# Mamba-style mixer on eight cores: the state times C on GpSimd, the sum over states on TensorE

## The chip, the cores and the metric

The kernel runs on the 8 cores of one Trainium2 chip, four to a die. Each core works on one sequence of the batch (2048 positions of 1024 channels) with its own copy of the weights; the cores exchange nothing. The metric is the device time of the slowest core in microseconds; lower is better.

## The reference

What is computed for one sequence `x` (2048 x 1024), cut to what matters:

```python
h  = layernorm(x)
x1, z = split(h @ W_in)                       # 2 x 2048 channels
x1 = silu(causal_conv4(x1) + conv_b)
dt_in, B, C = split(x1 @ W_x)                 # 1024, 16, 16 columns
dt = softplus(dt_in @ W_dt + b_dt)
for s in range(16):                           # states; A = -exp(A_log)
    state_s[l] = exp(dt[l]*A[:, s]) * state_s[l-1] + dt[l]*x1[l]*B[l, s]
y  = sum_s(state_s * C[:, s]) + x1            # D is all ones
x  = x + layernorm((y * silu(z)) @ W_out)
x  = x + layernorm(layernorm(x) @ W[idx] + b[idx])   # idx = argmax(logits + gumbel)
```

## The kernel before

Channels lie on the 128 partitions and positions along the row, so that the recurrence over positions is one scan instruction on VectorE. The sequence is cut in two halves of 1024 positions, and the 2048 channels in 16 tiles of 128 (`it`).

The program is a list of operations in one order, written out by the Python loops. `KB.op` records each with what it reads and writes; from that it works out the semaphores that it waits for, on other engines and on its own. Each engine then runs its own operations strictly in that order, DMA issues included (SyncE's queue "SP", GpSimd's queue "POOL"). A matmul that adds to a PSUM bank counts as writing it, so that each matmul of a sum waits for the one before it in the same bank.

The stages of a core, with their lines:

- layernorm of the first half (`emit_p1_lt`), then 32 tiles of the input projection (`emit_p2_ct`, L440), with the convolution on VectorE. Beside each tile run two steps in which the feed-forward weights are mixed by the mask (`_weff_step`: load L321 on POOL into one of two places, two matmuls L328).
- `emit_p3a_half(0)`: B and C (L584) and the dt input (L606), 320 matmuls, and then `rep_unit`, which spreads B and C of one state over all partitions (matmul L548, ScalarE copy L559).
- 16 times for the first half (`it` 0 to 15): `emit_p4`, the scans of 16 states, then `emit_p3b` for the next tile: load of `W_dt` on POOL (L637), loads of x1 and silu(z) on SP (L642, L647), 16 matmuls (L666), softplus on ScalarE (L675 to L691), VectorE's sums (L697) and dt*x1 (L703). Behind it the second half's layernorm (`it` 0 to 7) or four tiles of its input projection (`it` 8 to 15).
- `emit_p3a_half(1)`, and 16 times the same for the second half. Behind `it` 8 to 15 of it stands one early tile each of the output projection (`emit_mix_early`, 32 matmuls L850, evicted by ScalarE at L858).
- the tail, 16 tiles of 128 positions: output projection (L994, for the last eight), layernorms on VectorE (from L945), feed-forward (L1069).

In `emit_p4`, state `s` takes: on ScalarE the decay (L720, two buffers); on VectorE dt*x1*B (L726), the scan into one buffer `HLn` (L733, in the second half L747), in the first half a copy of its last column (L741), the product with C (L755) into one of two leaves `L0n`, `L1n`; and, every second or fourth state, sums of leaves in bf16 and of four states in f32 (L763 to L783). At the tile's end come x1 (L792) and silu(z) (L796), and a store on SP (L800). In `it` 0 of each half, `rep_unit` for state `s + 2` stands behind state `s`. `next_ps` deals out three PSUM banks (psA, psB, psE) in turn.

Of the kernel before, what the change touches and what calls it, by code (L numbers as in the profile page):

```python
# [22 lines left out]
class KB:  # L23
# [12 lines left out]
    def op(self, eng, fn, r=(), w=(), kind="compute", sem=None):  # L36
        deps = set()
        r = [self._norm(s) for s in r]
        w = [self._norm(s) for s in w]
        w = w + [s for s in r if s[0] in self.PSUM_KEYS]  # L40
        r = [s for s in r if s[0] not in self.PSUM_KEYS]
# [147 lines left out]
def build_nc():  # L189
# [26 lines left out]
    kb = KB()  # L216

    with ExitStack() as es:
# [24 lines left out]
        hcol = sb("hcol", [128, 256], F32)  # L243
# [3 lines left out]
        psA = pt("psA", [128, 512], F32)  # L247
        psB = pt("psB", [128, 512], F32)
# [459 lines left out]
        def emit_p4(half, it, lead_reps=False):  # L708
# [6 lines left out]
            YA = ("bigf", T2, T2 + 1024)  # L715
            for s in range(NS):
                sp = s % 2
                DA = ("bigf", T1 + sp * 1024, T1 + (sp + 1) * 1024)
                def f_da(e, it=it, s=s, sp=sp, DTB=DTB):
                    return e.activation(bigf[:, T1 + sp * 1024:T1 + (sp + 1) * 1024],  # L720
                                        bigf[:, DTB:DTB + 1024], AF.Exp,
                                        scale=pa[:, it * 16 + s:it * 16 + s + 1])
                kb.op("scalar", f_da, r=[DTK, ("pa", 0, 256)], w=[DA])
                DBU = ("sm", 6144, 7168)
                def f_dbu(e, s=s, par=par):
                    return e.tensor_mul(sm[:, 6144:7168],  # L726
# [2 lines left out]
                kb.op("vector", f_dbu, r=[DTXL, ("big_a", s * HF, (s + 1) * HF)],  # L729
                      w=[DBU])  # L730
                if half == 0:
                    def f_scan(e, sp=sp):
                        return e.tensor_tensor_scan(  # L733
                            big_b[:, HLn:HLn + 1024],
                            bigf[:, T1 + sp * 1024:T1 + (sp + 1) * 1024],
                            sm[:, 6144:7168],
                            0.0, ALU.mult, ALU.add)
                    kb.op("vector", f_scan, r=[DA, DBU], w=[HK])
                    ic = it * 16 + s
                    def f_hc(e, ic=ic):  # L740
                        return e.tensor_copy(hcol[:, ic:ic + 1],  # L741
                                             big_b[:, HLn + 1023:HLn + 1024])
                    kb.op("vector", f_hc, r=[HK], w=[("hcol", ic, ic + 1)])
                else:
                    ic = it * 16 + s
                    def f_scan(e, sp=sp, ic=ic):
                        return e.tensor_tensor_scan(  # L747
                            big_b[:, HLn:HLn + 1024],
                            bigf[:, T1 + sp * 1024:T1 + (sp + 1) * 1024],
                            sm[:, 6144:7168],  # L750
                            hcol[:, ic:ic + 1], ALU.mult, ALU.add)
                    kb.op("vector", f_scan, r=[DA, DBU, ("hcol", ic, ic + 1)], w=[HK])
                leaf = L0n if s % 2 == 0 else L1n
                def f_ch(e, s=s, leaf=leaf):
                    return e.tensor_mul(big_b[:, leaf:leaf + 1024],  # L755
                                        big_b[:, HLn:HLn + 1024],
                                        big_a[:, 16384 + s * HF:16384 + (s + 1) * HF])
                kb.op("vector", f_ch,
                      r=[HK, ("big_a", 16384 + s * HF, 16384 + (s + 1) * HF)],
                      w=[("big_b", leaf, leaf + 1024)])  # L760
                if s % 4 == 1:
                    def f_pair(e):
                        return e.tensor_add(big_b[:, L2n:L2n + 1024],  # L763
                                            big_b[:, L0n:L0n + 1024],
                                            big_b[:, L1n:L1n + 1024])
                    kb.op("vector", f_pair, r=[LK[0], LK[1]], w=[LK[2]])
                if s % 4 == 3:
                    def f_pair1(e):
                        return e.tensor_add(big_b[:, L0n:L0n + 1024],  # L769
                                            big_b[:, L0n:L0n + 1024],  # L770
                                            big_b[:, L1n:L1n + 1024])
                    kb.op("vector", f_pair1, r=[LK[0], LK[1]], w=[LK[0]])
                    def f_quad(e):
                        return e.tensor_add(big_b[:, L0n:L0n + 1024],  # L774
                                            big_b[:, L2n:L2n + 1024],
                                            big_b[:, L0n:L0n + 1024])
                    kb.op("vector", f_quad, r=[LK[2], LK[0]], w=[LK[0]])
                    if s == 3:
                        kb.op("vector", lambda e: e.tensor_copy(bigf[:, T2:T2 + 1024],
                                                                big_b[:, L0n:L0n + 1024]),  # L780
                              r=[LK[0]], w=[YA])
                    else:
                        kb.op("vector", lambda e: e.tensor_add(bigf[:, T2:T2 + 1024],  # L783
                                                               bigf[:, T2:T2 + 1024],
                                                               big_b[:, L0n:L0n + 1024]),
                              r=[LK[0], YA], w=[YA])
# [3 lines left out]
            YF = ("bigf", T0, T0 + 1024)  # L790
            def f_yf(e, par=par):
                return e.tensor_add(bigf[:, T0:T0 + 1024], bigf[:, T2:T2 + 1024],  # L792
                                    sm[:, (2 + par) * 1024:(3 + par) * 1024])
            kb.op("vector", f_yf, r=[YA, XCL], w=[YF])
            def f_yg(e, par=par):
                return e.tensor_mul(big_b[:, YGn:YGn + 1024], bigf[:, T0:T0 + 1024],  # L796
                                    sm[:, (4 + par) * 1024:(5 + par) * 1024])
            kb.op("vector", f_yg, r=[YF, SZL], w=[("big_b", YGn, YGn + 1024)])
# [375 lines left out]
```

How the kernel before makes its waits and increments, by code:

```python
                def body(eng):  # L155
                    for o in eng_ops:
                        for (s, v) in o["waits"]:
                            eng.wait_ge(sems[s], v)
                        inst = o["fn"](eng)
                        if o["marked"]:
                            s, v, inc = o["token"]
                            inst.then_inc(sems[s], inc)
                    if engname == "sync":
                        for (s, v) in final_waits:
                            eng.wait_ge(sems[s], v)
```

## Time and profile before

| | us |
|---|---|
| median of 3 runs (4691.73 to 4701.43) | 4694.76 |
| span of the profiled execution, slowest core | 4690.0 |
| the same, all cores | 4670.5 to 4690.0 |
| VectorE busy | 2962.5 (63%) |
| TensorE busy | 1718.8 (37%) |
| ScalarE busy | 1085.7 (23%) |
| GpSimd busy | 186.4 (4%) |

The spans of the profile run from the first to the last instruction of a core; the device time has some 5 us around them. A busy share is a mean over stages with different limits: the scans take about two thirds of the span, and TensorE's matmuls most of the rest. TensorE's granted clock is told as a share of 2.4 GHz: 1.00 or 0.50.

### The profile page before, as it was taken

How to read it: one execution, taken by the hardware profiler on the slowest of the kernel's cores; microseconds unless marked ns; L12 is line 12 of the kernel's file. 1: busy time of each engine (PE TensorE's matmuls, PEld its weight loads, DVE VectorE, ACT ScalarE, POOL GpSimd, SP SyncE). 2: the span in 40 equal slices, each digit the busy share in tenths (PEclk: the TensorE clock that was granted, in tenths of full speed). 3: DMA queues.
4: the chain of work that ended last, by engine and by line, in shares of the span. 5: the costliest groups of instructions: out<-in, count | busy, mean ns of one | idle time of the engine just before them, and what ended most of it. 6: DMA issues, size and time to landing. Idle time of an engine off the chain costs nothing.

```text
span 4690.0 us, 21555 instructions; the slowest of 8 cores (4670.5 to 4690.0 us)
## 1 busy us (share of the span) xinstructions
PE 1718.8 (37%) x3396; PEld 350.1 (7%) x3461; DVE 2962.5 (63%) x3227; ACT 1085.7 (23%) x1550; POOL 186.4 (4%) x345
## 2 busy tenths in 40 slices
PE   2775763000101333333367521001224222045455
PEld 0121110000000000000011100000000000011010
DVE  3221017888888777777710388888888888674333
ACT  2121024222222222222200332222232232110000
POOL 0111000000000000000000000001001000000000
PEclk9897555555555555555555555555555555555555
DMA  2665000000000111111110011001001000210000
GB/s 59 114 118 99 0 2 16 14 14 25 20 11 11 27 27 27 27 27 27 27 59 0 12 20 27 14 18 27 14 16 32 16 9 18 85 63 27 18 26 19
DMA packets 70421, 142.42 MB, mean 30 GB/s; under 512 B 10030, under 2 KB 10158, under 8 KB 70166
## 3 DMA queue, kind: packets, MB, share of 16 engines
q0 software_dynamic: 33968, 63.23, 8.2%
q1 hardware_dynamic: 36326, 77.82, 4.9%
q8 instruction: 40, 0.66, 0.1%
q14 instruction: 87, 0.71, 0.1%
HBM read 151.80 MB, written 37.75 MB: 40 GB/s over the span
## 4 chain that ended last, share of the span: by engine, by line
DVE 54%; PE 21%; issue 11%; DMA 6%; ACT 5%; DVEq 1%; SPq 1%; POOL 0%; ACTq 0%; POOLq 0%
DVE big_b L747 12%; DVE big_b L733 12%; DVE big_b L755 6%; DVE sm L726 6%; DMA sm<-d_sz 3%; DVE bigf L783 2%; PE psA L606 2%; PE psE L606 2%; PE psB L440 2%; PE psA L440 2%; PE psB L606 2%; PE psE L440 2%; DVE big_b L769 2%; DVE big_b L774 2%; PE psA L994 2%
## 5 line engine op out<-in xcount | busy, mean ns | idle before, releaser
L720 ACT ACTIVATE bigf<-bigf,pa 128x1024 f32<-128x1024 f32 x512 | 584.5, 1148 | 1634.8 <-DVE big_b L747 802.7
L733 DVE TENSOR_TENSOR_SCAN big_b<-bigf,sm 128x1024 bf16<-128x1024 f32 x256 | 586.6, 2292 | 146.6 <-ACT bigf L720 106.5
L747 DVE TENSOR_TENSOR_SCAN big_b<-bigf,hcol,sm 128x1024 bf16<-128x1024 f32 x256 | 601.8, 2351 | 64.5 <-DVE sm L726 42.2
L697 DVE TENSOR_TENSOR bigf<-bigf 128x512 f32<-128x512 f32 x64 | 41.4, 686 | 539.3 <-ACT bigf L691 539.3
L755 DVE TENSOR_TENSOR big_b<-big_b,big_a 128x1024 bf16<-128x1024 bf16 x512 | 351.9, 687 | 27.9 <-DVE big_b L747 1.6
L726 DVE TENSOR_TENSOR sm<-sm,big_a 128x1024 bf16<-128x1024 bf16 x512 | 350.9, 685 | 1.9 <-ACT big_a L559 0.2
L440 PE MATMUL psB<-arena,big_b 128*128 128x512 bf16 x335 | 168.1, 502 | 229.7 <-ACT bigf L680 106.5
L440 PE MATMUL psA<-arena,big_b 128*128 128x512 bf16 x329 | 162.5, 494 | 231.4 <-ACT bigf L680 158.0
L440 PE MATMUL psE<-arena,big_b 128*128 128x512 bf16 x336 | 168.3, 501 | 167.9 <-ACT bigf L680 106.5
L410 PE MATMUL psT<-big_b 128*128 128x128 bf16 x32 | 8.5, 266 | 599.3 <-DVE big_b L403 590.9
L666 PE MATMUL psE<-arena,big_b 128*128 128x512 bf16 x166 | 97.6, 588 | 341.9 <-ACT bigf L680 318.9
L945 DVE TENSOR_REDUCE statn<-bigf 128x1 f32<-128x1024 f32 x48 | 58.5, 1219 | 241.5 <-ACT bigf L1001 238.2
L666 PE MATMUL psB<-arena,big_b 128*128 128x512 bf16 x174 | 102.2, 588 | 281.0 <-ACT bigf L680 256.2
L666 PE MATMUL psA<-arena,big_b 128*128 128x512 bf16 x163 | 95.7, 587 | 282.2 <-ACT bigf L680 256.7
L472 DVE COPY tails<-convh 128x3 f32<-128x3 f32 x16 | 4.0, 251 | 223.4 <-ACT convh L450 223.4
L482 DVE SCALAR_TENSOR_TENSOR convh<-convh,wcol 128x1024 f32<-128x1024 f32 x96 | 123.4, 1285 | 10.4 <-DVE convh L482 0.5
L783 DVE TENSOR_TENSOR bigf<-bigf,big_b 128x1024 f32<-128x1024 f32 x96 | 117.6, 1225 | 10.0
L703 DVE TENSOR_TENSOR sm<-bigf,sm 128x1024 bf16<-128x1024 f32 x32 | 39.2, 1225 | 120.0 <-DMA sm<-d_sz 119.7
L606 PE MATMUL psE<-big_a,big_b 128*128 128x512 bf16 x170 | 99.8, 587 | 28.1 <-PE psE L606 4.4
L606 PE MATMUL psA<-big_a,big_b 128*128 128x512 bf16 x170 | 99.8, 587 | 28.1 <-PE psA L606 4.4
L850 PE MATMUL psC<-big_b,arena 128*128 128x512 bf16 x123 | 72.2, 587 | 83.5 <-ACT big_b L858 62.7
L606 PE MATMUL psB<-big_a,big_b 128*128 128x512 bf16 x160 | 93.9, 587 | 22.4
(178 smaller groups left out, 2480.5 us busy)
## 6 DMA issues: line engine op xcount, KB each, us to landing
big_b<-w_in POOLq DMA_DIRECT2D x64, 256.0 KB, 4.2
sm<-ffn_w POOLq DMA_DIRECT2D x64, 256.0 KB, 5.9
convh<-x SPq DMA_DIRECT2D x16, 512.0 KB, 3.5
big_b<-w_dt POOLq DMA_DIRECT2D x32, 256.0 KB, 4.2
sm<-d_xconv SPq DMA_DIRECT2D x32, 256.0 KB, 3.4
sm<-d_sz SPq DMA_DIRECT2D x32, 256.0 KB, 4.1
d_yg<-big_b SPq DMA_DIRECT2D x32, 256.0 KB, 2.5
bigf<-x SPq DMA_DIRECT2D x16, 512.0 KB, 4.3
```

The costliest lines, as they stand in the source:

```text
L440: return e.matmul(ps[:, 0:512], big_b[:, rbase + lane * 1024 + dt_ * 128:rbase + lane * 1024 + dt_ * 128 + 128], arena[:, dt_ * 1024 + lc2 ...
L482: return e.scalar_tensor_tensor(convh[:, 1027:1027 + 1024], convh[:, k:k + 1024], wcol[:, ct * 4 + k:ct * 4 + k + 1], convh[:, 1027:1027 + ...
L606: return e.matmul(ps[:, 0:512], big_b[:, ct * 1056 + dp * 128:ct * 1056 + dp * 128 + 128], big_a[:, ct * 1024 + lc2 * 512:ct * 1024 + lc2 ...
L666: return e.matmul(ps[:, 0:512], big_b[:, WDTn + par * 1024 + dp * 128:WDTn + par * 1024 + dp * 128 + 128], arena[:, base_h + dp * 1024 + l ...
L720: return e.activation(bigf[:, T1 + sp * 1024:T1 + (sp + 1) * 1024], bigf[:, DTB:DTB + 1024], AF.Exp, scale=pa[:, it * 16 + s:it * 16 + s + 1])
L726: return e.tensor_mul(sm[:, 6144:7168], sm[:, par * 1024:(par + 1) * 1024], big_a[:, s * HF:(s + 1) * HF])
L733: return e.tensor_tensor_scan(big_b[:, HLn:HLn + 1024], bigf[:, T1 + sp * 1024:T1 + (sp + 1) * 1024], sm[:, 6144:7168], 0.0, ALU.mult, ALU ...
L747: return e.tensor_tensor_scan(big_b[:, HLn:HLn + 1024], bigf[:, T1 + sp * 1024:T1 + (sp + 1) * 1024], sm[:, 6144:7168], hcol[:, ic:ic + 1] ...
L755: return e.tensor_mul(big_b[:, leaf:leaf + 1024], big_b[:, HLn:HLn + 1024], big_a[:, 16384 + s * HF:16384 + (s + 1) * HF])
L769: return e.tensor_add(big_b[:, L0n:L0n + 1024], big_b[:, L0n:L0n + 1024], big_b[:, L1n:L1n + 1024])
L774: return e.tensor_add(big_b[:, L0n:L0n + 1024], big_b[:, L2n:L2n + 1024], big_b[:, L0n:L0n + 1024])
L783: kb.op("vector", lambda e: e.tensor_add(bigf[:, T2:T2 + 1024], bigf[:, T2:T2 + 1024], big_b[:, L0n:L0n + 1024]), r=[LK[0], YA], w=[YA])
```

## The change

Four things are changed. In `KB.op`, a tensor operation no longer waits for another tensor operation. `next_ps` deals out two banks, psA and psB. In `emit_p4` the scan writes `HLn` and `L2n` in turn, the product with C is an operation of GpSimd, and the sums of leaves on VectorE are gone: for each state two matmuls with the identity add its leaf to psE and psV, two more add x1 at the end, and VectorE multiplies the banks with silu(z) in two halves.

```diff
+        if eng == "tensor" and kind == "compute":
+            deps = {d for d in deps if self.plan[d]["eng"] != "tensor"}
...
-            return [(psA, "psA"), (psB, "psB"), (psE, "psE")][pscnt[0] % 3]
+            return [(psA, "psA"), (psB, "psB")][pscnt[0] % 2]
...
+                hb = HLn if s % 2 == 0 else L2n
+                HKs = ("big_b", hb, hb + 1024)
...
-                    kb.op("vector", f_scan, r=[DA, DBU], w=[HK])
+                    kb.op("vector", f_scan, r=[DA, DBU], w=[HKs])
...
-                kb.op("vector", f_ch,
-                      r=[HK, ("big_a", 16384 + s * HF, 16384 + (s + 1) * HF)],
+                kb.op("gpsimd", f_ch,
+                      r=[HKs, ("big_a", 16384 + s * HF, 16384 + (s + 1) * HF)],
                       w=[("big_b", leaf, leaf + 1024)])
-                if s % 4 == 1:
-                    def f_pair(e):
...
-                    kb.op("vector", f_pair, r=[LK[0], LK[1]], w=[LK[2]])
-                if s % 4 == 3:
...
+                for n2 in range(2):
+                    ps, pk = (psE, "psE") if n2 == 0 else (psV, "psV")
+                    def f_acc(e, s=s, n2=n2, leaf=leaf, ps=ps):
+                        return e.matmul(ps[:, 0:512], identb,
+                                        big_b[:, leaf + n2 * 512:leaf + n2 * 512 + 512],
+                                        start=(s == 0), stop=False)
...
                 if lead_reps and s + 2 < NS:
                     rep_unit(0, s + 2)
                     rep_unit(1, s + 2)
...
+            for n2 in range(2):
+                ps, pk = (psE, "psE") if n2 == 0 else (psV, "psV")
+                def f_accx(e, n2=n2, ps=ps, par=par):
+                    return e.matmul(ps[:, 0:512], identb,
+                                    sm[:, (2 + par) * 1024 + n2 * 512:(2 + par) * 1024 + n2 * 512 + 512],
+                                    start=False, stop=True)
...
+                def f_yg(e, n2=n2, ps=ps, par=par):
+                    return e.tensor_mul(big_b[:, YGn + n2 * 512:YGn + n2 * 512 + 512], ps[:, 0:512],
+                                        sm[:, (4 + par) * 1024 + n2 * 512:(4 + par) * 1024 + n2 * 512 + 512])
```

## Rows read from the trace of the kernel before

**Rows 1.** Windows: stretch, length, busy us (instructions) by engine, PEclk, DMA share, GB/s.

```profile
93.30:402.80 309.50, 231.68 (x628) 62.31 (x640) 77.78 (x80) 62.17 (x95) 61.66 (x107) 0.92 0.62 111
476.00:663.00 187.00, 146.39 (x255) 27.25 (x261) 0.00 (x0) 9.93 (x17) 0.00 (x0) 0.50 0.00 0
4260.00:4690.00 430.00, 232.76 (x446) 45.42 (x454) 153.52 (x235) 35.86 (x130) 0.00 (x0) 0.50 0.06 22
```

**Rows 2.** Timeline, one state: start us, duration, engine, line, operation, [idle before <-releaser].

```profile
849.42 0.69 DVE L726 TENSOR_TENSOR sm<-sm,big_a 128x1024 bf16<-128x1024 bf16 x1
850.28 2.29 DVE L733 TENSOR_TENSOR_SCAN big_b<-bigf,sm 128x1024 bf16<-128x1024 f32 x1 [0.17 <-DVE sm L726]
...
852.72 1.15 ACT L720 ACTIVATE bigf<-bigf,pa 128x1024 f32<-128x1024 f32 x1 [5.69 <-DVE big_b L733]
...
852.75 0.68 DVE L755 TENSOR_TENSOR big_b<-big_b,big_a 128x1024 bf16<-128x1024 bf16 x1
```

**Rows 3.** Timeline: first and last scan of `it` 1, first half.

```profile
792.61 2.29 DVE L733 TENSOR_TENSOR_SCAN big_b<-bigf,sm 128x1024 bf16<-128x1024 f32 x1 [3.78 <-ACT bigf L720]
...
862.84 2.29 DVE L733 TENSOR_TENSOR_SCAN big_b<-bigf,sm 128x1024 bf16<-128x1024 f32 x1 [0.17 <-ACT bigf L685]
```

**Rows 4.** Timeline, TensorE: one bank, a change of bank, two banks by turns.

```profile
486.86 1.32 PE L606 MATMUL psE<-big_a,big_b 128*128 128x512 bf16 x2
...
487.97 0.63 PE L606 MATMUL psA<-big_a,big_b 128*128 128x512 bf16 x1
...
208.44 0.38 PE L328 MATMUL psC<-sm,big_b 128*128 128x512 bf16 x1
...
208.66 0.38 PE L328 MATMUL psD<-sm,big_b 128*128 128x512 bf16 x1
```

**Rows 5.** Timeline, VectorE: one layernorm of the tail and the next tile's.

```profile
4391.79 1.22 DVE L945 TENSOR_REDUCE statn<-bigf 128x1 f32<-128x1024 f32 x1 [29.75 <-ACT bigf L1001]
...
4443.48 1.22 DVE L945 TENSOR_REDUCE statn<-bigf 128x1 f32<-128x1024 f32 x1 [29.75 <-ACT bigf L1001]
```

**Rows 6.** Two lines' instructions: ns min/median/max, first and last start; landing of L321.

```profile
L321 POOL DMA_DIRECT2D sm<-ffn_w x64: 527/530/957, 2.7 to 394.7; - x64
...
DMA to landing us min/median/max: 4.2/5.9/9.4
...
L472 DVE COPY tails<-convh x16: 169/263/264, 105.4 to 393.5; 128x3 f32<-128x3 f32 x16
```

**Rows 7.** Timeline, VectorE, from `it` 1 to `it` 2 of the first half.

```profile
876.39 1.23 DVE L703 TENSOR_TENSOR sm<-bigf,sm 128x1024 bf16<-128x1024 f32 x1 [3.62 <-DMA sm<-d_sz]
...
888.36 2.29 DVE L733 TENSOR_TENSOR_SCAN big_b<-bigf,sm 128x1024 bf16<-128x1024 f32 x1 [3.78 <-ACT bigf L720]
```

**Rows 8.** Page, part 6: issue by line, KB each, median us to landing.

```profile
big_b<-w_dt POOLq DMA_DIRECT2D x32, 256.0 KB, 4.2
```

**Rows 9.** Timeline, ScalarE: first and last step of one half of softplus.

```profile
860.59 0.67 ACT L675 ACTIVATE bigf<-psE,bdtcol 128x512 f32<-128x512 f32 x1
...
862.85 0.72 ACT L691 ACTIVATE bigf<-bigf,cpool 128x512 f32<-128x512 f32 x1
```

**Rows 10.** Timeline: first and last scan of `it` 0, first half.

```profile
681.15 2.29 DVE L733 TENSOR_TENSOR_SCAN big_b<-bigf,sm 128x1024 bf16<-128x1024 f32 x1 [3.46 <-ACT bigf L720]
...
767.17 2.29 DVE L733 TENSOR_TENSOR_SCAN big_b<-bigf,sm 128x1024 bf16<-128x1024 f32 x1 [0.17 <-DVE sm L726]
```

**Rows 11.** Timeline, `it` 0: TensorE and ScalarE spread B and C.

```profile
743.89 0.58 PE L548 MATMUL psD<-big_b 16*128 16x512 bf16 x1 [0.94 <-ACT big_a L559]
...
745.05 0.59 ACT L559 CAST big_a<-psC 128x512 bf16<-128x512 f32 x1
...
745.30 0.58 PE L548 MATMUL psD<-big_b 16*128 16x512 bf16 x1 [0.33 <-ACT big_a L559]
```

**Rows 12.** Timeline, input projection: issue of two weight loads, the next step's matmul.

```profile
331.89 1.08 POOL L321 DMA_DIRECT2D sm<-ffn_w  x2
...
339.50 0.38 PE L328 MATMUL psC<-sm,big_b 128*128 128x512 bf16 x1
```

More of the change, by code:

```diff
@@ L714, in emit_p4 @@
             SZL = ("sm", (4 + par) * 1024, (5 + par) * 1024)
-            YA = ("bigf", T2, T2 + 1024)
             for s in range(NS):
@@ L731, in emit_p4, with f_scan @@
                 if half == 0:
-                    def f_scan(e, sp=sp):
+                    def f_scan(e, sp=sp, hb=hb):
                         return e.tensor_tensor_scan(
-                            big_b[:, HLn:HLn + 1024],
+                            big_b[:, hb:hb + 1024],
                             bigf[:, T1 + sp * 1024:T1 + (sp + 1) * 1024],
@@ L737, in f_scan, with f_hc @@
                             0.0, ALU.mult, ALU.add)
-                    kb.op("vector", f_scan, r=[DA, DBU], w=[HK])
+                    kb.op("vector", f_scan, r=[DA, DBU], w=[HKs])
                     ic = it * 16 + s
-                    def f_hc(e, ic=ic):
+                    def f_hc(e, ic=ic, hb=hb):
                         return e.tensor_copy(hcol[:, ic:ic + 1],
-                                             big_b[:, HLn + 1023:HLn + 1024])
-                    kb.op("vector", f_hc, r=[HK], w=[("hcol", ic, ic + 1)])
+                                             big_b[:, hb + 1023:hb + 1024])
+                    kb.op("vector", f_hc, r=[HKs], w=[("hcol", ic, ic + 1)])
                 else:
                     ic = it * 16 + s
-                    def f_scan(e, sp=sp, ic=ic):
+                    def f_scan(e, sp=sp, ic=ic, hb=hb):
                         return e.tensor_tensor_scan(
-                            big_b[:, HLn:HLn + 1024],
+                            big_b[:, hb:hb + 1024],
                             bigf[:, T1 + sp * 1024:T1 + (sp + 1) * 1024],
@@ L751, in f_scan, with f_ch @@
                             hcol[:, ic:ic + 1], ALU.mult, ALU.add)
-                    kb.op("vector", f_scan, r=[DA, DBU, ("hcol", ic, ic + 1)], w=[HK])
+                    kb.op("vector", f_scan, r=[DA, DBU, ("hcol", ic, ic + 1)], w=[HKs])
                 leaf = L0n if s % 2 == 0 else L1n
-                def f_ch(e, s=s, leaf=leaf):
+                def f_ch(e, s=s, leaf=leaf, hb=hb):
                     return e.tensor_mul(big_b[:, leaf:leaf + 1024],
-                                        big_b[:, HLn:HLn + 1024],
+                                        big_b[:, hb:hb + 1024],
@@ L767, in emit_p4 @@
-                if s % 4 == 3:
[L768 to L786, printed above, removed]
@@ new lines, in emit_p4 @@
+                for n2 in range(2):
[4 more added lines that the diff above has]
+                                        start=(s == 0), stop=False)
+                    kb.op("tensor", f_acc,
+                          r=[("big_b", leaf, leaf + 1024), ("big_b", 27136, 27264)],
+                          w=[pk])
@@ L789, in emit_p4 @@
                     rep_unit(1, s + 2)
[L790 to L798, printed above, removed]
+            for n2 in range(2):
[4 more added lines that the diff above has]
+                                    start=False, stop=True)
+                kb.op("tensor", f_accx, r=[XCL, ("big_b", 27136, 27264)], w=[pk])
+                def f_yg(e, n2=n2, ps=ps, par=par):
+                    return e.tensor_mul(big_b[:, YGn + n2 * 512:YGn + n2 * 512 + 512], ps[:, 0:512],
+                                        sm[:, (4 + par) * 1024 + n2 * 512:(4 + par) * 1024 + n2 * 512 + 512])
+                kb.op("vector", f_yg, r=[pk, SZL],
+                      w=[("big_b", YGn + n2 * 512, YGn + n2 * 512 + 512)])
             def f_spyg(e, it=it, half=half):
```

3 lines of the change are left out of this document (removed).

## Prediction

> **What bounds the kernel now.** I read the windows by stage first, because the change touches two kinds of stage. In the input projection, in `emit_p3a_half` and in the tail TensorE sets the pace, and it is slow there: 256 matmuls fill the window from 476 to 663 us, 187/255 = 0.73 us apart, at a granted clock of 0.50, with no other engine at work [rows 1]. The timeline says why. Inside one bank each matmul starts 0.73 us after the last (1.32 - 0.58), but at a change of bank, where no matmul is waited for, after 0.37 us (487.97 against 486.86 + 0.74); two banks by turns at full clock come 0.22 us apart [rows 4]. So half of that time is each matmul waiting for the end of the one before. In the tail's last eight tiles a period of 51.7 us [rows 5] holds 48 such matmuls, 35 us.
>
> In the two halves of scans VectorE is the bound. Read one state: L726 0.69 us, the scan 2.29, the product with C 0.68; had the next L726 stood where the product stands, a state would take 852.75 - 849.42 = 3.33 us [rows 2]. The run of 16 states, first scan to end of last, takes 862.84 + 2.29 - 792.61 = 72.5 us [rows 3], so (72.5 - 2.3)/15 = 4.68 per state with the sums of leaves.
>
> **The product on GpSimd.** The change takes the product and all sums off VectorE. What it can save at most is 15 x (4.68 - 3.33) = 20 us per `it`. What it costs hangs on two things that this trace does not show: how long GpSimd takes, and whether it can read two operands while VectorE reads two.
>
> Its price first. The lower bound is VectorE's own 0.68 us for the product [rows 2]; the upper, the dearest operation of this shape with two inputs, the scan, 2.29 us. GpSimd's only rows here are DMA issues at 0.53 us each [rows 6], an engine that works by program, so I take the dear end, 2.3 us. The Trainium skill, GPSIMD Engine Reference, § 3.1 Elementwise, gives GpSimd about 2.6 cycles per element with two inputs at 1.2 GHz, an estimated 2.2 us for 1024 elements; the sum below would be some 45 us lower by it, and no run here shows it.
>
> Then the sharing. Two lines of this trace show the two engines holding each other up while the convolution and the loads run side by side: VectorE's small copy L472 takes 169 or 263 ns for the same work, GpSimd's issue L321 527 or up to 957 ns [rows 6]. Behind scans I see no such thing in the rows, but there GpSimd only issues DMAs and reads no tiles. After the change it reads two tiles for 2.3 us in every state, and VectorE's L726 and scan also read two. My forecast is that these exclude each other: the chain of a state becomes 0.69 + 2.29 + 2.3 + two handovers of 0.15 (the decay L720 starts 0.15 us after the scan's end, 852.72 against 852.57 [rows 2]) = 5.6 us. A second state buffer doesn't help, since it only allows an overlap that the reads refuse. The Trainium skill, SBUF — State Buffer, § Who interferes with whom, says just this: an operation of VectorE with two SBUF inputs and one of GpSimd that reads SBUF share a port, and the second waits until the first is done. By that rule the sum stays as it is here; the rows above agree with a shared lock, but show it only for other operations.
>
> So a run takes 15 x 5.6 + 2.3 = 86.3 us, 13.8 more than now; 30 of the 32 `it`: +414 us.
>
> **The ends of each `it`.** Now VectorE's L703 ends at 877.6, 12.5 us behind the last scan (865.1), because it waits for loads that SP issues behind the store [rows 7]; the softplus of the next `it` is long done by then. After the change TensorE runs in order: the next `it`'s matmuls stand behind the sums of state 15, which wait for GpSimd. GpSimd's queue holds the `W_dt` load behind that product too. From the last scan's end: 0.15 + 2.3 for the product, 4.2 from issue to landing of the load [rows 8], then 16 matmuls unlinked at half clock. At the 0.37 to 0.43 us that rows 4 allow (512 columns at 1.2 GHz are 0.43) that ends at about 14; then 3.0 us of ScalarE (860.59 to 863.57 [rows 9]), and 0.7 + 1.23 for L697 and L703: 19.1, so +6.6. What follows (the second half's layernorm or projection, then decay and scan at 888.36 [rows 7]) shifts with it: the projection's matmuls lose the head start that a third bank gave them but come faster, which I count as even. 24 ends at +6.6 = +158. Behind the last seven, 32 matmuls of `emit_mix_early` now also stand in line, 7 to 14 us more, and ScalarE's eviction of them stands before the next decay; part is hidden, I take +11: +77. In the second half up to 16 issues of loads on GpSimd (0.53 us each [rows 6]) lie between two `it`; they end before the next scan does and cost nothing; uncovered they would be 8.5 us.
>
> **The first `it` of each half.** `rep_unit` for state s + 2 stands behind state s on TensorE, now behind sums that wait for GpSimd, and its copies stand on ScalarE before the decay of s + 1. So one state hangs on the last without overlap: product 2.45, two sums and a handover 0.95, two units 3.15 (the second bank's turn comes 1.41 us after the first, its last copy ends 1.75 us later [rows 11]), decay 1.15, handover 0.15, scan 2.29: 10.1, and up to 0.7 more for L726. 14 states at 10.4 and two at 5.6 with the closing scan: 154 us, against 767.17 + 2.29 - 681.15 = 88.3 now [rows 10]. Twice +65: +130.
>
> **The matmuls without waits.** In `emit_p3a_half` with the first softplus 336 matmuls per half go from 0.73 to between 0.37 (half clock) and 0.22 us (full clock) [rows 4]; the clock stood at 0.92 in the input projection, where the two banks' matmuls ran by turns [rows 1], so a denser stream should raise it from half: I take 0.30: -145 each, -290, bounds -242 and -344. In the tail 8 x 48 matmuls in bursts at 0.33: -155, bounds -139 and -197. The input projection takes 309.5/32 = 9.67 us per tile [rows 1]; its next limit is the weight load, issued for 1.1 us [rows 12], landing in 5.9 (at most 9.4) [rows 6], with some 1.3 us of the step's matmuls behind it: 8.3, so -40, bounds 0 (the present slack, 339.50 against a landing at about 338, is small [rows 12]) and -55. Together -485, bounds -380 and -596.
>
> **The sum.** 4690 + 414 + 158 + 77 + 130 - 485 = 4984 us of span, made against the profiled execution; the median of the runs is 4694.8, 4.8 above that span, so 4990 of device time.
>
> **The rivals.** First, *no exclusion*: GpSimd works beside VectorE and a state takes 3.33. A run is then 52.3 us, -20.2 x 30 = -606; the first `it` of each half still hang (+60 each); span 4690 - 606 + 120 + 235 - 485 = 3954, so 3960. For it: 2.3 us fit into 3.33, and no scan in this trace was longer beside GpSimd's issues. Against: those issues read nothing. Second, *partial*: both are stretched, or the product is cheap (0.68 would make 4.0 per state by the serial chain). At 4.3 us per state the runs give (15 x 4.3 + 2.3 - 72.5) x 30 = -171, and the end is at 4690 - 171 + 125 + 235 - 485 = 4394, so 4400. The point that decides the sign is 15P + 2.3 - 72.5 = 4, P = 4.95 us per state: below it the change is faster. Three operations in series come to 5.28 without any handover. Third, *one bank stays serial*: unlinked matmuls that add into one bank keep their 0.73 us, since the rows of 0.37 and 0.22 are all of two banks; then the gain of 485 is gone and serial scans end at 5475.
>
> **How the numbers follow.** Serial 0.66 (around 4990, own range 4800 to 5160: P from 5.3 to 5.8, and the bounds of the matmuls), partial 0.16 (4080 to 4670), no exclusion 0.14 (3830 to 4090), one bank serial 0.04. I predict 4990. The range 4200 to 5200 leaves out no exclusion, the serial bank and about 0.02 of the others. What a measurement can tell here is 0.2%, 9 us. Faster: 0.14 + nearly all of partial, 0.15, + 0.05 of the serial case, where the matmuls give their most: 0.34. Same 0.02, slower 0.64.
>
> **What would show it.** In the changed profile: scans (L733's and L747's successors) or L726 much longer than 2.29 and 0.69, or starting late, whenever GpSimd's product runs, and some 5.6 us from scan to scan; undisturbed 2.29 with 3.3 from scan to scan would make it wrong by a thousand us. The product's own time beside no VectorE work stands at state 15. L606's spacing should be 0.2 to 0.4, with the clock rising in that window; L703 of the next `it` should end some 19 us behind the last scan; the run of `it` 0 should be near 154 us; the tail's period near 37.

## The result

The changed kernel takes 4998.8 us (median of 4 runs, 4995.6 to 5000.8) against 4694.8 (4691.7 to 4701.4): ratio 1.0645, 95% interval 1.063 to 1.066. The forecast was 4990, range 4200 to 5200. The number is right, but partly by luck: one reason for it is right, and another that the prediction did not see supplies the loss.

The profiled execution spans 4999.3 us on its slowest core, 309 more than before's 4690.0. The windows of the changed kernel, as in [rows 1]: the input projection, the `dt` matmuls of `emit_p3a_half(0)`, one run of scans (`it` 2).

```profile
core 6: us, PE busy (x) PEld busy (x) DVE busy (x) ACT busy (x) POOL busy (x), PEclk, DMA share, GB/s
93.20:380.00 286.80, 183.98 (x627) 66.52 (x638) 77.65 (x80) 61.44 (x94) 61.46 (x106) 0.80 0.73 119
431.00:486.20 55.20, 54.94 (x250) 24.85 (x254) 0.00 (x0) 9.30 (x16) 0.00 (x0) 1.00 0.00 1
807.80:897.50 89.70, 14.81 (x29) 2.04 (x30) 61.04 (x46) 17.00 (x15) 37.48 (x15) 0.50 0.00 0
```

The 256 matmuls that took 183 of the 187 us of [rows 1] at a granted clock of 0.50 now take 55.2 us at 1.00, 0.22 us apart. The run of 16 scans, in contrast, takes 89.7 us instead of the 72.5 of [rows 3]. The costliest groups (busy us, mean ns of one, idle before it and what ended it) say where that time is:

```profile
L758 POOL TENSOR_TENSOR big_b<-big_b,big_a 128x1024 bf16<-128x1024 bf16 x512 | 1302.5, 2544 | 2477.8 <-DVE big_b L750 1160.3
L736 DVE TENSOR_TENSOR_SCAN big_b<-bigf,sm 128x1024 bf16<-128x1024 f32 x256 | 752.7, 2940 | 621.1 <-PE psV L767 415.9
L750 DVE TENSOR_TENSOR_SCAN big_b<-bigf,hcol,sm 128x1024 bf16<-128x1024 f32 x256 | 762.6, 2979 | 566.8 <-PE psV L767 409.6
```

The scans L736 and L750 (L733 and L747 before) are the same instructions as before and last 2.94 and 2.98 us in the mean instead of 2.29 and 2.35. And for 826 us in all (415.9 + 409.6) VectorE stands idle before them until a matmul of TensorE ends; no scan of the kernel before waits for one. Not all of that is a loss: without this wait the scans stand behind the product instead, and the time falls by 312 us (first experiment). The timeline of two states in the second half shows both (start us, us, engine, line; L729 is the multiplication L726 of before, L758 GpSimd's product, L767 the sums):

```profile
3025.91 0.69 DVE L729 TENSOR_TENSOR sm<-sm,big_a 128x1024 bf16<-128x1024 bf16 x1
3025.95 2.63 POOL L758 TENSOR_TENSOR big_b<-big_b,big_a 128x1024 bf16<-128x1024 bf16 x1 [3.90 <-DVE big_b L750]
3026.85 3.88 DVE L750 TENSOR_TENSOR_SCAN big_b<-bigf,hcol,sm 128x1024 bf16<-128x1024 f32 x1 [0.24 <-DVE sm L729]
3030.83 0.69 DVE L729 TENSOR_TENSOR sm<-sm,big_a 128x1024 bf16<-128x1024 bf16 x1
3030.87 2.63 POOL L758 TENSOR_TENSOR big_b<-big_b,big_a 128x1024 bf16<-128x1024 bf16 x1 [2.29 <-DVE big_b L750]
3034.03 0.63 PE L767 MATMUL psV<-big_b 128*128 128x512 bf16 x1
3034.90 2.35 DVE L750 TENSOR_TENSOR_SCAN big_b<-bigf,hcol,sm 128x1024 bf16<-128x1024 f32 x1 [3.37 <-PE psV L767]
```

The first scan starts at once beside the product and is held: the product ends at 3028.58, the scan 2.15 us later. The second may not start: it waits for the sum's matmul, which waits for the product. So one state is handed on in 4.9 us, the next in 6.5, by turns, and a run of 16 takes 89.0 us; in the first half, where a copy of the state's last column stands behind each scan, 89.9.

The second wait isn't in the algorithm. In the order of the work, what a scan overwrites in the second state buffer (columns 19968 to 20992 of `big_b`) no matmul of the sums reads; they read the leaves (17920 to 19968). But the planner's table still holds one entry for the selectors of B and C, columns 18432 to 20480, from the load in `emit_p3a_half`. The planner drops an entry only when one write covers it whole, and leaves and state buffer cover it in three pieces. Every read of a leaf is noted as a read of that entry as well, and a scan that writes into its last 512 columns waits for all of them. The first state buffer starts at 16896 and ends at 17920, outside the entry: there the scan starts freely. In `it` 0 of each half the overlap is real: `rep_unit` for state s + 2 reads selector columns that earlier states have by then overwritten, in both kernels (what it spreads from them is no longer B and C), and its matmuls wait for the operations that wrote them.

By stages, after against before, the 309 us are:

| stage | before | after | difference | predicted |
|---|---|---|---|---|
| 30 runs of 16 scans | 72.5 and 72.8 | 89.9 and 89.0 | +505 | +414 |
| ends of 30 `it` | 23.4, 43.4; 12.9 to 16.2 | 29.0, 48.0; 19.3 to 23.5 | +180 | +235 |
| first `it` of each half | 88.3, 88.0 | 155.8, 156.6 | +136 | +130 |
| input projection | 309.4 | 286.8 | -23 | -40 |
| wait for the loads of `w_x` behind it | 26.1 | 33.2 | +7 | 0 |
| `emit_p3a_half` to the first scan (the second from the last scan on) | 252.3, 299.7 | 89.4, 142.4 | -320 | -290 |
| tail behind the last scan | 650.6 | 474.7 | -176 | -155 |

Two figures in a cell stand for the two halves of the sequence; in the row of the ends they are means of the first half's `it` 0 to 7 and 8 to 14, and behind the semicolon stands the range of the second half. The rows compare the slowest core of each kernel. For the projection that is a poor pair: from its first to its last matmul it takes 288 to 308 us on the eight cores before (median 292; the slowest core has the 308) and 262 to 282 after (median 269), 23 less by the medians too.

### The profile page after: what moved, and what is told of

Same layout as the page of the kernel before. It is cut to its first block, busy times and chain, and to the rows that moved or that the text cites. A ratio compares the mean times of both kernels' runs of the same rounds, so it can differ in the third digit from the quotient of the medians.

```text
span 4999.3 us, 22587 instructions; the slowest of 8 cores (4968.3 to 4999.3 us)
## 1 busy us (share of the span) xinstructions
PE 1490.9 (30%) x4463; PEld 444.3 (9%) x4549; DVE 2546.9 (51%) x2203; ACT 1089.9 (22%) x1550; POOL 1489.0 (30%) x857
## 4 chain that ended last, share of the span: by engine, by line
DVE 43%; PE 18%; POOL 15%; issue 7%; ACT 7%; DMA 7%; DVEq 1%; SPq 0%; ACTq 0%; POOLq 0%
DVE big_b L750 15%; POOL big_b L758 15%; DVE big_b L736 15%; PE psE L767 3%; DVE sm L729 3%; DMA big_b<-w_dt 3%; PE psV L767 2%; DVE convh L484 2%; PE psB L668 2%; PE psB L442 2%; DMA d_xconv<-big_a 1%; PE psA L608 1%; PE psB L608 1%; PE psA L442 1%; ACT bigf L721 1%
## 5 line engine op out<-in xcount | busy, mean ns | idle before, releaser
L758 POOL TENSOR_TENSOR big_b<-big_b,big_a 128x1024 bf16<-128x1024 bf16 x512 | 1302.5, 2544 | 2477.8 <-DVE big_b L750 1160.3
L736 DVE TENSOR_TENSOR_SCAN big_b<-bigf,sm 128x1024 bf16<-128x1024 f32 x256 | 752.7, 2940 | 621.1 <-PE psV L767 415.9
L750 DVE TENSOR_TENSOR_SCAN big_b<-bigf,hcol,sm 128x1024 bf16<-128x1024 f32 x256 | 762.6, 2979 | 566.8 <-PE psV L767 409.6
L767 PE MATMUL psE<-big_b 128*128 128x512 bf16 x483 | 282.9, 586 | 2514.5 <-POOL big_b L758 2514.5
L767 PE MATMUL psV<-big_b 128*128 128x512 bf16 x512 | 324.0, 633 | 178.5 <-POOL big_b L758 178.5
L729 DVE TENSOR_TENSOR sm<-sm,big_a 128x1024 bf16<-128x1024 bf16 x512 | 357.6, 698 | 27.2 <-ACT big_a L561 0.2
L767 PEld LDWEIGHTS psE<-big_b 128*128 128x128 bf16 x512 | 53.2, 104 | 3101.9 <-issue 3101.9
L531 POOL DMA_DIRECT2D big_b<-w_in x58 | 30.7, 530 | 446.3 <-PE psD L330 175.9
L442 PE MATMUL psA<-arena,big_b 128*128 128x512 bf16 x502 | 132.1, 406 | 4.4 <-ACT bigf L682 3.8
L668 PE MATMUL psB<-arena,big_b 128*128 128x512 bf16 x254 | 109.5, 607 | 70.6 <-DMA big_b<-w_dt 68.5
L784 DVE TENSOR_TENSOR big_b<-psE,sm 128x512 bf16<-128x512 f32 x32 | 22.1, 692 | 126.5 <-PE psE L779 126.5
L561 ACT CAST big_a<-psD 128x512 bf16<-128x512 f32 x64 | 37.5, 585 | 206.5 <-PE psD L550 206.4
L479 DVE TENSOR_SCALAR convh<-convh,wcol 128x1024 f32<-128x1024 f32 x32 | 24.3, 760 | 107.3 <-ACT convh L452 104.4
L668 PE MATMUL psA<-arena,big_b 128*128 128x512 bf16 x254 | 77.8, 459 | 0.3 <-issue 0.2
```

The costliest lines, as they stand in the source:

```text
L442: return e.matmul(ps[:, 0:512], big_b[:, rbase + lane * 1024 + dt_ * 128:rbase + lane * 1024 + dt_ * 128 + 128], arena[:, dt_ * 1024 + lc2 ...
L668: return e.matmul(ps[:, 0:512], big_b[:, WDTn + par * 1024 + dp * 128:WDTn + par * 1024 + dp * 128 + 128], arena[:, base_h + dp * 1024 + l ...
L729: return e.tensor_mul(sm[:, 6144:7168], sm[:, par * 1024:(par + 1) * 1024], big_a[:, s * HF:(s + 1) * HF])
L736: return e.tensor_tensor_scan(big_b[:, hb:hb + 1024], bigf[:, T1 + sp * 1024:T1 + (sp + 1) * 1024], sm[:, 6144:7168], 0.0, ALU.mult, ALU.add)
L750: return e.tensor_tensor_scan(big_b[:, hb:hb + 1024], bigf[:, T1 + sp * 1024:T1 + (sp + 1) * 1024], sm[:, 6144:7168], hcol[:, ic:ic + 1], ...
L758: return e.tensor_mul(big_b[:, leaf:leaf + 1024], big_b[:, hb:hb + 1024], big_a[:, 16384 + s * HF:16384 + (s + 1) * HF])
```

## Experiments

Eight kernels ran, four at a time beside the kernel before (4692.9 us in both groups). The first four take the change apart.

**No false wait.** The stale entry is dropped from the planner's table once the first `it` of a half has overwritten all of it:

```diff
+            if it >= 1:
+                lst = kb.bufs["big_b"]
+                lst[:] = [en for en in lst if (en[0], en[1]) != (SEL0, SEL0 + 2048)]
             for s in range(NS):
```

> The changed kernel, with the planner's stale entry of the selector load dropped from its table from the second `it` of each half on, so that a scan into the second state buffer no longer waits for TensorE's reads of the leaves. Theory A (the port is shared in series, and the false wait pays the rest): every state goes at the pitch of the states that have no such wait in the changed kernel's trace, 4.92 us, all scans but the first are stretched to some 3.88 us, a run of 16 states falls from 89.9 and 89.0 to 15 x 4.92 + 2.3 = 76.1 us, 30 times -13 = -400, time about 4600 us, just under the kernel before. Theory B (the prediction's own size: the series itself costs 5.6 to 5.8 us per state, and the wait on TensorE only hides it): runs stay at 86 to 90, time within 1% of 4999. Theory C (no sharing, only the wait): scans at 2.29 everywhere, runs of 52, about 3870 us.

Measured: 4687.0 us, ratio to before 0.9985 (0.9974 to 0.9997), 312 less than the changed kernel. So the wait on TensorE is real, and without it the change as a whole costs nothing and brings nothing that matters. The second half does what theory A says, 76.1 us per run. The first half doesn't: 82.4. Its timeline, one state (L732 is the multiplication, L761 the product, L747 the copy of the state's last column that only this half has):

```profile
713.80 2.29 DVE L739 TENSOR_TENSOR_SCAN big_b<-bigf,sm 128x1024 bf16<-128x1024 f32 x1 [0.24 <-DVE sm L732]
716.19 0.15 DVE L747 CAST hcol<-big_b 128x1 f32<-128x1 bf16 x1
716.23 2.12 POOL L761 TENSOR_TENSOR big_b<-big_b,big_a 128x1024 bf16<-128x1024 bf16 x1 [3.22 <-DVE big_b L739]
716.26 2.64 DVE L732 TENSOR_TENSOR sm<-sm,big_a 128x1024 bf16<-128x1024 bf16 x1
719.14 2.29 DVE L739 TENSOR_TENSOR_SCAN big_b<-bigf,sm 128x1024 bf16<-128x1024 f32 x1 [0.24 <-DVE sm L732]
```

And the second half:

```profile
3080.82 0.69 DVE L732 TENSOR_TENSOR sm<-sm,big_a 128x1024 bf16<-128x1024 bf16 x1
3080.86 2.63 POOL L761 TENSOR_TENSOR big_b<-big_b,big_a 128x1024 bf16<-128x1024 bf16 x1 [2.29 <-DVE big_b L753]
3081.75 3.88 DVE L753 TENSOR_TENSOR_SCAN big_b<-bigf,hcol,sm 128x1024 bf16<-128x1024 f32 x1 [0.24 <-DVE sm L732]
```

Where the product starts 0.03 us ahead (first half), it runs in 2.12 us and the 0.69 us multiplication shows 2.64: it ends 0.55 us behind the product. Where the multiplication starts 0.04 us ahead (second half), it keeps its 0.69, and the product (2.63), then the scan (3.88) are stretched. Each of the three can be the one that stands still. The pitch, from one state's scan to the next, is 5.34 in the first case, 4.92 in the second.

In the changed kernel the first half has the other order, for even and for odd states (here the scans before them end at 713.24 and 719.82):

```profile
713.41 0.68 DVE L729 TENSOR_TENSOR sm<-sm,big_a 128x1024 bf16<-128x1024 bf16 x1
713.44 2.62 POOL L758 TENSOR_TENSOR big_b<-big_b,big_a 128x1024 bf16<-128x1024 bf16 x1 [2.35 <-DVE big_b L736]
...
720.00 0.68 DVE L729 TENSOR_TENSOR sm<-sm,big_a 128x1024 bf16<-128x1024 bf16 x1
720.23 2.43 POOL L758 TENSOR_TENSOR big_b<-big_b,big_a 128x1024 bf16<-128x1024 bf16 x1 [4.17 <-DVE hcol L744]
```

The stale entry does that too, since dropping it is all that differs. The copy of the last column (L744) reads the second state buffer at odd states, so it is noted as a reader of the entry, and the product, which writes a leaf, waits for it: it starts 0.41 us behind the scan's end instead of 0.14. At even states the planner's list for the product has the scan before a wait for GpSimd's own product of the state before, long done; without the entry the scan comes last. There it starts 0.20 us behind the scan. That this one wait more in line takes the 0.06 us is argued, not run by itself.

**One state buffer.** Every scan writes the first buffer, so the next scan waits for the product by semaphore:

```diff
-                hb = HLn if s % 2 == 0 else L2n
+                hb = HLn
```

> The changed kernel with every scan writing the first state buffer, so that scan s + 1 waits for the product of state s by semaphore. The stale entry does not reach this buffer, so the false wait is gone too. Theory A (series on the port): product 2.63 us beside the next multiplication, handover 0.15 to 0.2 on each side, scan 2.29 or 2.35: 5.2 to 5.3 us per state, run 81 us, time about 4750, faster than the changed kernel with its two buffers and 2 to 4% slower than two buffers without the false wait. Theory D (the second buffer does what it is there for): slower than the changed kernel, over 5000. No scan should be longer than 2.36 us under A, since the semaphore keeps the scan off the product; L729 or the product are still stretched where they meet.

Measured: 4761.3 us, 1.0147 (1.0132 to 1.0162). It is 237 us faster than the changed kernel: the second buffer as built is a loss, since it lies under the stale entry. No scan is longer than 2.36 us; the second half's states are now a plain series:

```profile
3090.68 0.69 DVE L729 TENSOR_TENSOR sm<-sm,big_a 128x1024 bf16<-128x1024 bf16 x1
3090.72 2.63 POOL L758 TENSOR_TENSOR big_b<-big_b,big_a 128x1024 bf16<-128x1024 bf16 x1 [2.67 <-DVE big_b L750]
3093.51 2.35 DVE L750 TENSOR_TENSOR_SCAN big_b<-bigf,hcol,sm 128x1024 bf16<-128x1024 f32 x1 [2.15 <-POOL big_b L758]
```

5.29 us per state, runs of 81.8; the first half has 82.4 to 82.8, the same as with two buffers and no false wait. So a second buffer free of that wait is worth 74 us of time: next to nothing in the first half and 5.7 us per run in the second (1.6% where 2 to 4% were expected), where the held scan has started already and ends 2.15 us behind the product, while here it starts 0.16 behind it and ends 2.51 behind.

**The product on VectorE**, with the sums still on TensorE; against the run with one state buffer:

```diff
-                kb.op("gpsimd", f_ch,
+                kb.op("vector", f_ch,
```

> The changed kernel with the product with C back on VectorE and one state buffer; the sums stay on TensorE and TensorE's own waits stay removed. Per state 0.69 + 0.17 + 2.29 + 0.15 + 0.68 and one issue gap, 4.0 to 4.05 us from the rows of before; run 15 x 4.05 + 2.3 = 63 us instead of 89.5: -27 x 30 = -800; the ends of each `it` lose GpSimd's 2.4 us: -75; the first `it` of each half lose 3.3 us or more per state: -100. Theory A (GpSimd's product is the whole loss): 4000 to 4120 us, faster than both kernels. Theory E (the sums on TensorE cost something of their own, by order or by clock, that GpSimd's product hides): runs above 68 us, `it` ends no shorter, over 4300.

Measured: 3971.6 us, 0.8464 (0.8447 to 0.8481). One state:

```profile
699.55 2.29 DVE L736 TENSOR_TENSOR_SCAN big_b<-bigf,sm 128x1024 bf16<-128x1024 f32 x1 [0.17 <-DVE sm L729]
701.95 0.15 DVE L744 CAST hcol<-big_b 128x1 f32<-128x1 bf16 x1
702.05 0.69 DVE L758 TENSOR_TENSOR big_b<-big_b,big_a 128x1024 bf16<-128x1024 bf16 x1
702.66 0.68 DVE L729 TENSOR_TENSOR sm<-sm,big_a 128x1024 bf16<-128x1024 bf16 x1
703.51 2.29 DVE L736 TENSOR_TENSOR_SCAN big_b<-bigf,sm 128x1024 bf16<-128x1024 f32 x1 [0.17 <-DVE sm L729]
```

3.96 us per state, runs of 61.2 to 62.1, so it came out 28 us below the expected bracket: against the changed kernel the runs give 837 us instead of 800, the ends of the `it` 139 instead of 75, the first `it` of the halves only 59 instead of 100. Against the run with one state buffer only the product's engine differs, and that costs 790 us: some 620 in the runs, some 50 in the first two `it` of the halves together and the rest at the ends of the `it`.

**TensorE's waits alone**, in the kernel before (product and sums on VectorE, three banks):

```diff
+        if eng == "tensor" and kind == "compute":
+            deps = {d for d in deps if self.plan[d]["eng"] != "tensor"}
```

> The kernel before with one part of the change alone: TensorE's matmuls no longer wait for earlier matmuls of TensorE (the planner drops these dependencies), product and sums stay on VectorE, three banks stay. If the removed waits are what sped up the dense stages, it gains what the changed kernel gained there: 22 + 163 + 157 + 176 = 518 us, time about 4180. If the two banks of the changed kernel, or the free time on VectorE and ScalarE, had a part in it, less: over 4260.

Measured: 4121.4 us, 0.8781 (0.8765 to 0.8797): 571 less, 53 more than expected. The runs of scans stay at 72.5 and 72.8, so it lies outside them: some 17 us at the ends of the `it`, the rest in the dense stages. The projection and the `dt` matmuls:

```profile
93.60:340.50 246.90, 170.72 (x627) 64.53 (x638) 77.67 (x80) 61.00 (x94) 54.64 (x103) 0.89 0.84 138
392.70:447.90 55.20, 54.93 (x250) 24.82 (x254) 0.00 (x0) 9.27 (x16) 0.00 (x0) 1.00 0.00 1
```

The `dt` matmuls are as in the changed kernel, 55.2 us. The projection is 40 us shorter than there (286.8) on the slowest cores, and 23 by the medians of the eight (246 from first to last matmul, against 269): the third bank, which the change takes away, is the only difference between the two in that stage. DMA is busy 0.84 of it instead of 0.73.

The next four ask what exactly excludes what, and put the gains together.

**GpSimd writes only.** On top of the run without the false wait:

```diff
-                    return e.tensor_mul(big_b[:, leaf:leaf + 1024], ...
+                    return e.memset(big_b[:, leaf:leaf + 1024], 0.0)
```

> The run no_false_wait with GpSimd's product replaced by a memset of the leaf: GpSimd keeps its place in the chain, its write and its handovers, but reads no tile (the product with C is left out). Theory A (what excludes are the reads of both engines): scans 2.29 and 2.35 us all through, the multiplication before them 0.69, pitch 3.33 us per state as in the rows of before without the product, run 52.3 instead of 82.4 and 76.1: -15 x 30.1 - 15 x 23.8 = -808, time 3870 or some 30 less if the memset is short. Theory F (any access of GpSimd blocks, its writes too): scans or multiplications stretched by the memset's own length, pitch at 2.3 us plus that length.

Measured: 3823.8 us, a single run, some 46 below the sum. The runs give 780 us instead of 808; the ends of the `it`, where the memset is 1.2 us shorter than the product, give 34 more, and the first `it` of the halves, which the sum left out, 48. One state:

```profile
716.96 0.95 POOL L761 MEMSET big_b<- 128x1024 bf16 x1 [2.44 <-DVE big_b L739]
717.02 0.68 DVE L732 TENSOR_TENSOR sm<-sm,big_a 128x1024 bf16<-128x1024 bf16 x1
717.94 2.29 DVE L739 TENSOR_TENSOR_SCAN big_b<-bigf,sm 128x1024 bf16<-128x1024 f32 x1 [0.24 <-POOL big_b L761]
```

The multiplication runs in 0.68 us inside the memset's 0.95. Pitch 3.39, runs of 53.1 to 53.5: the overlap that the change is made for exists when GpSimd reads nothing. In this row the memset ends before the scan starts. In three states of this trace it came late, and the scan started 0.26 to 0.28 us before its end:

```profile
767.19 0.95 POOL L761 MEMSET big_b<- 128x1024 bf16 x1 [2.72 <-DVE hcol L747]
767.88 2.29 DVE L739 TENSOR_TENSOR_SCAN big_b<-bigf,sm 128x1024 bf16<-128x1024 f32 x1 [0.24 <-DVE sm L732]
```

These scans keep their 2.29 us and end 2.03 us behind the memset, sooner than the 2.14 of a held one behind a product.

**GpSimd copies the state**, one tile read instead of two:

```diff
-                    return e.tensor_mul(big_b[:, leaf:leaf + 1024], ...
+                    return e.tensor_copy(big_b[:, leaf:leaf + 1024], big_b[:, hb:hb + 1024])
```

> The run no_false_wait with GpSimd's product replaced by a copy of the state to the leaf: one tile read instead of two (the factor C is left out). Theory A (VectorE's two-tile operations exclude any read of GpSimd): scans of the second half stretched by what is left of the copy after the multiplication, multiplications of the first half stretched to about the copy's length; pitch = copy + 2.3 in the second half, copy + 3.2 in the first; if the copy takes 2.1 us like the product, the same 76 and 82 us. Theory G (it takes two tiles on GpSimd's side; it is bandwidth and not a lock): scans 2.29 and 2.35, pitch near 3.33, run 52 to 55, time below 3900.

Measured: 4128.2 us, a single run. First half:

```profile
716.46 1.04 POOL L761 COPY big_b<-big_b 128x1024 bf16<-128x1024 bf16 x1 [3.20 <-DVE big_b L739]
716.50 1.54 DVE L732 TENSOR_TENSOR sm<-sm,big_a 128x1024 bf16<-128x1024 bf16 x1
718.28 2.29 DVE L739 TENSOR_TENSOR_SCAN big_b<-bigf,sm 128x1024 bf16<-128x1024 f32 x1 [0.24 <-DVE sm L732]
```

The multiplication is held again and ends 0.54 us behind a copy that takes 1.04. In the second half scans last 2.80, the copy 1.57. The pitch is 4.25 in the first half and, from runs of 59.9, 3.84 in the second; theory A's copy + 3.2 and copy + 2.3 give 4.24 and 3.87 with the copy's own rows. GpSimd takes half as long for the copy as for the product, and the loss shrinks with it. One tile read by GpSimd is enough to hold VectorE. The Trainium skill, SBUF — State Buffer, § Who interferes with whom, has both results as a rule: an operation of VectorE with two SBUF inputs collides with one of GpSimd that reads SBUF and not with one that only writes it, and issue order decides which of the two stands still. The rows here agree, and show it for the scan too: 3.88 instead of 2.35.

**The state's column on ScalarE.** On top of the run without the false wait:

```diff
-                        return e.tensor_copy(hcol[:, ic:ic + 1],
+                        return e.copy(hcol[:, ic:ic + 1],
-                    kb.op("vector", f_hc, r=[HKs], w=[("hcol", ic, ic + 1)])
+                    kb.op("scalar", f_hc, r=[HKs], w=[("hcol", ic, ic + 1)])
```

> The run no_false_wait with the copy of the state's last column (first half only) on ScalarE instead of VectorE. In that run the halves differ: in the first the product starts 0.03 us before the multiplication, which is stretched to 2.64 (pitch 5.34); in the second, without the column copy, the multiplication starts 0.04 us first, and the scan behind it is stretched to 3.88 (pitch 4.92). Theory H (whoever starts first holds the port, and that copy decides): first half as the second, scans 3.88, run 15 x 4.92 + 2.3 = 76.1 instead of 82.4: 15 x -6.3 = -95, time about 4590. If the halves differ for another reason (the scan with its start column, data), runs of the first half stay at 82.

Measured: 4604.6 us, 0.9811 (0.9787 to 0.9835); runs of the first half 76.1, as expected. The runs gain 95 us; on the slowest core the first scan stands 15 us later than in the run without the false wait, before any instruction that the edit moves. The order is turned round:

```profile
714.81 0.69 DVE L732 TENSOR_TENSOR sm<-sm,big_a 128x1024 bf16<-128x1024 bf16 x1
714.85 2.63 POOL L761 TENSOR_TENSOR big_b<-big_b,big_a 128x1024 bf16<-128x1024 bf16 x1 [2.29 <-DVE big_b L739]
716.20 3.42 DVE L739 TENSOR_TENSOR_SCAN big_b<-bigf,sm 128x1024 bf16<-128x1024 f32 x1 [0.70 <-ACT bigf L724]
```

The scan starts later here, because ScalarE's decay now stands behind the column copy, and is shorter by the same amount: it ends 2.14 us behind the product (717.48) whenever it started. So a lead of a few hundredths of a us between two engines decides 0.42 us per state.

**The best of it.** The product on VectorE, `rep_unit` for state s + 2 ahead of the sums of state s, and three banks until the first scans:

```diff
+            if three[0]:
+                return [(psA, "psA"), (psB, "psB"), (psE, "psE")][pscnt[0] % 3]
             return [(psA, "psA"), (psB, "psB")][pscnt[0] % 2]
...
+                if lead_reps and s + 2 < NS:
+                    rep_unit(0, s + 2)
+                    rep_unit(1, s + 2)
                 for n2 in range(2):
...
-                if lead_reps and s + 2 < NS:
-                    rep_unit(0, s + 2)
-                    rep_unit(1, s + 2)
```

> The run product_on_vector with two more edits: in the first `it` of each half the four matmuls that spread B and C of state s + 2 stand ahead of the sums of state s on TensorE, and the input projection of the first half keeps three banks. If the first `it` hangs because these matmuls stand behind sums that wait for the product (the prediction's reason), its run falls from 127 to 80 to 90 us, twice some -40; if not, it stays at 127. If the bank taken away costs the input projection its lead (302.5 us until the first scan's preparation in the changed kernel's manner, 246.8 us of projection with three banks against 275 to 282 with two), another -30 to -38. Together 3972 - 80 - 35 = about 3855.

Measured: 3859.8 us, 0.8218 (0.8202 to 0.8234). The first `it` of the halves fall from 127.3 and 126.5 to 82.5 and 82.0: the sums ahead in TensorE's queue were what made them hang. The first scan stands 22 us earlier (474.6 against 496.1), where 30 to 38 were expected: by the medians of the eight cores the projection is 23 us shorter (247 against 270 from its first to its last matmul).

Put in a row, the change comes apart like this:

| step | us | difference |
|---|---|---|
| before | 4692.9 | |
| TensorE's waits on itself removed | 4121.4 | -571 |
| sums on TensorE, two banks | 3971.6 | -150 |
| product on GpSimd, one state buffer | 4761.3 | +790 |
| second state buffer, without the false wait | 4687.0 | -74 |
| the stale entry, with its false waits of scan and product | 4998.8 | +312 |

## Why the prediction was right, and where it was not

**Exclusion.** Right, in the direction that counts. GpSimd's reads and VectorE's two-tile operations don't run together; the memset and the copy show that it is the reading. The rivals of no exclusion and of a serial bank are out: a bank that takes 16 matmuls in a row takes one in 0.22 us.

```profile
444.60 3.62 PE L608 MATMUL psB<-big_a,big_b 128*128 128x512 bf16 x16
```

**The size of a state.** Here the forecast was right by two errors. The term P = 5.6 us was meant as 0.69 + 2.29 + 2.3 + two handovers of 0.15. Without the false wait it is 5.34 in the first half and 4.92 in the second. The product takes 2.11 us, not 2.3, where nothing runs beside it, as at state 15:

```profile
895.17 2.29 DVE L736 TENSOR_TENSOR_SCAN big_b<-bigf,sm 128x1024 bf16<-128x1024 f32 x1 [3.44 <-PE psV L767]
...
897.86 2.11 POOL L758 TENSOR_TENSOR big_b<-big_b,big_a 128x1024 bf16<-128x1024 bf16 x1 [4.16 <-DVE hcol L744]
899.92 0.59 POOL L639 DMA_DIRECT2D big_b<-w_dt  x1
```

And a held operation has started: when it is let go it needs 0.13 to 0.21 us less than alone, where the prediction charged a handover. 4.92 lies below the prediction's own break-even of 4.95, 5.34 above it. With the true P the runs would have cost +198 us instead of +414 (15 x 9.9 + 15 x 3.3), and the same sum would have given 4690 + 198 + 158 + 77 + 130 - 485 + 5 = 4773. The change without the false wait came out at 4687, the ends and the dense stages being cheaper too: no loss. The loss of 6.5% is that of the stale entry's false waits, a step that the prediction doesn't have. It read the planner's rule for the order of the work, but not which entries the new buffer's columns meet in its table. That the sum came within 15 us of the span measured is luck: its seven terms miss by +91, -55, +6, +17, +7, -30 and -21 us in the order of the table.

**"A second state buffer doesn't help"** fell, in both directions: as built it costs 237 us, and freed from the stale entry it brings 74.

**The ends of the `it`.** Mechanism right, and its first term nearly to the tenth: in `it` 2 L703's successor L705 ends 19.05 us behind the last scan (897.46), predicted 19.1.

```profile
915.28 1.23 DVE L705 TENSOR_TENSOR sm<-bigf,sm 128x1024 bf16<-128x1024 f32 x1 [0.17 <-DVE bigf L699]
...
926.98 2.29 DVE L736 TENSOR_TENSOR_SCAN big_b<-bigf,sm 128x1024 bf16<-128x1024 f32 x1 [3.79 <-ACT bigf L721]
```

The next scan follows 29.5 us behind the last one's end. The eight ends of this kind cost 5.6 us in the mean (23.4 to 29.0) where +6.6 was put, the seven with the second half's projection and convolution 4.6, the first eight of the second half 5.8, the seven with `emit_mix_early` 8 instead of 11: +180 against +235. The sum counted 24 + 7 ends; 30 lie between two runs of a half.

**The first `it`.** 155.8 and 156.6 us against 154; the cause, matmuls in line behind sums, is shown by the last run, there with the product on VectorE.

**The dense matmuls.** -512 with the longer wait for `w_x` against -485. Mis-sized: the `dt` matmuls go at 0.22 us with the clock at 1.00, the low bound, not 0.30. In the tail's last tiles one follows the other after 30.4 us (layernorms at 4781.43 and 4811.86) instead of the 51.7 of [rows 5]; 37 was predicted.

```profile
4781.43 1.22 DVE L934 TENSOR_REDUCE statn<-bigf 128x1 f32<-128x1024 f32 x1 [8.08 <-ACT bigf L990]
...
4811.86 1.22 DVE L934 TENSOR_REDUCE statn<-bigf 128x1 f32<-128x1024 f32 x1 [8.42 <-ACT bigf L990]
```

The idle time before it fell from 29.75 to 8.08. In the input projection the term of -40 left out what the third bank is worth, some 23 us there: with two banks it came to -23, with three to -46 by the medians of the cores (292, 269, 246), inside the bounds of 0 and -55. At the ends, where the prediction counted the bank's loss against the faster matmuls "as even", the seven concerned came out 2 us better than that.

**What stays open.** At the even states of the changed kernel's first half the planner's list says why the product starts second, but no run changes that wait alone. That a scan runs undisturbed beside a GpSimd instruction that only writes rests on three states with 0.26 to 0.28 us of overlap.

## What to carry to other kernels

Before a tile operation goes to GpSimd, look for two-tile operations of VectorE at the same time: here the two engines took turns, and 0.69 us on VectorE became 2.11 us on GpSimd that VectorE had to wait for. Before a buffer is put where something else lay, follow the planner's table for those columns: an entry overwritten in pieces stays, and hangs later work on reads that it has nothing to do with. When a scan or a multiplication suddenly lasts longer, look for the other engine's instruction that ends 2.1 or 0.5 us earlier; when it starts late, for the semaphore.

## What the runs showed of the hardware

- An instruction that is locked out counts as running: it starts, stands still and shows a longer duration. Its end tells when it was let go: scan 2.14 to 2.15 us behind the product's end (2.29 and 2.35 alone), multiplication 0.54 to 0.55 (0.69 alone), product 1.98 behind the multiplication (2.11 alone). So 0.13 to 0.21 us of each are done while it waits.
- GpSimd on a bf16 tile of 128x1024: product of two tiles 2.11 to 2.12 us, copy 1.04, memset 0.95; VectorE's product of the same tiles takes 0.69.
- Matmuls that don't wait for each other came 0.22 us apart into one bank, and the clock was granted at 1.00 for those 55 us on the slowest core. On cores 4 and 5 of the same execution it shows 0.81 in part of this stretch (455 to 478 us), beside the 1.00 and 0.50 named at the start, and they took 61 and 59 us for it.
- Between the scans, where TensorE has two short sums per state, the granted clock was 0.50, and unlinked matmuls behind them came 0.42 us apart (eight of L668 from 904.75 to 908.11).
